# An embedding bag: each gather of a tile waits for the landing of the gather two places ahead

## The edit

Inside a tile, gather `l` (from the third on) waits until gather `l - 2` has landed. The landings of even and odd gathers count on two semaphores of the buffer, so that each wait names one gather. VectorE works out for each tile how many landings each of the two has had before it (`arrived`) and after it (`arrival`), and waits for both before it sums. A tile now has at least two gathers. The first two gathers of a tile don't wait for a landing.

```diff
--- before.py
+++ after.py
@@ -36,6 +36,11 @@
 BUFFERS = 8
 SLOTS = BUFFERS // 2
 PUT_AT = 2
+
+def turn(l):
+    return l % 2
+
+
 
 
 PARTED_AT = {0: 9, 1: 13, 2: 17, 3: 21, 4: 25, 5: 29}
@@ -101,7 +106,7 @@
     assert TILES % BUFFERS == 0 and BUFFERS % 2 == 0 and BODIES > 1
     assert J % CHUNKS == 0 and GROUPS * GROUP >= HALF and PER_CHUNK % 2 == 0 and CHUNKS * PER_CHUNK == LAST
     assert STAGES % AHEAD == 0 and P_COLUMNS % 2 == 0 and L < 32 and LAST_BAGS == 4 and 2 * EVICTIONS % SETS == 0
-    assert TRIO * L <= 64 and WIDE <= 512 and HALF == 2 * P and 2 * PARTS * E <= 512
+    assert L % 4 == 0 and TRIO * L <= 64 and WIDE <= 512 and HALF == 2 * P and 2 * PARTS * E <= 512
     assert (M - 1) * V + J * P <= F * V and F * V + SKIP < 1 << 24
 
     table_rows = tables.rearrange("f v e -> (f v) e")
@@ -155,7 +160,8 @@
         place_now = sb("place_now", [P, BUFFERS], I32)
         rank = sb("rank", [P, TILES], I32)
         depth = sb("depth", [P, TILES], I32)
-        arrival = sb("arrival", [P, TILES], I32)
+
+        arrived, arrival = (sb(name, [P, 2, TILES], I32) for name in ("arrived", "arrival"))
         is_nan = sb("is_nan", [P, max(BLOCKS, SLOTS) * E], U8)
 
         FIRST_HALVES = slice(0, 2)
@@ -190,7 +196,10 @@
         before = piece(L + 1, F32)
         shift = piece(L + 1, F32)
         below = piece(L + 1, F32)
-        rank_f, depth_f, arrival_f = piece(TILES, F32), piece(TILES, F32), piece(TILES, F32)
+        rank_f, depth_f = piece(TILES, F32), piece(TILES, F32)
+
+        runs_f = until[:, 4 * TILES:(4 + L // 4) * TILES].rearrange("p (t q) -> p t q", t=TILES)
+        turn_f, arrival_f = (until[:, 2 * x * TILES:2 * (x + 1) * TILES].rearrange("p (x t) -> p x t", x=2) for x in range(2))
         halves = piece(P + L + 1).bitcast(F16)
         tri, has_sum, before_h = halves[:, 0:2 * P], halves[:, 2 * P:2 * P + L + 1], halves[:, 2 * P + L + 1:2 * (P + L + 1)]
 
@@ -234,8 +243,9 @@
         records_ready = sem("records_ready")
         records_out = sem("records_out")
         depths_ready = sem("depths_ready")
+        scanned = sem("scanned")
         buffer_ready = [sem(f"buffer_ready{k}") for k in range(BUFFERS)]
-        rows_in = [sem(f"rows_in{k}") for k in range(BUFFERS)]
+        rows_in = [[sem(f"rows_in{k}_{x}") for x in range(2)] for k in range(BUFFERS)]
         fill_begun = sem("fill_begun")
         added = sem("added")
         gathered_ready = sem("gathered_ready")
@@ -401,15 +411,21 @@
 
                 pool.wait_ge(buffer_ready[k], b * 32 + 32)
                 pool.sem_inc(fill_begun, 1)
-                n = pool.value_load(depth[0:1, bass.ds(b + column(k), 1)], min_val=1, max_val=L)
+                n = pool.value_load(depth[0:1, bass.ds(b + column(k), 1)], min_val=2, max_val=L)
+                landed = [pool.value_load(arrived[0:1, x, bass.ds(b + column(k), 1)], min_val=0, max_val=16 * L * BODIES)
+                          for x in range(2)]
                 with ExitStack() as deeper:
                     for l in range(L):
-                        if l:
+                        if l > 1:
                             deeper.enter_context(pool.If(n > l))
+                        x = turn(l)
+                        if l > 1:
+                            pool.wait_ge(rows_in[k][x], landed[x] + 16 * sum(turn(i) == x for i in range(l)))
+                            pool.sem_inc(fill_begun, 1)
                         nc.gpsimd.indirect_dma_start(
                             out=rows[:, k, l * E:(l + 1) * E], out_offset=None, in_=table_rows,
                             in_offset=bass.IndirectOffsetOnAxis(ap=row_now[:, k, l:l + 1], axis=0),
-                            bounds_check=last_row, oob_is_err=False).then_inc(rows_in[k], 16)
+                            bounds_check=last_row, oob_is_err=False).then_inc(rows_in[k][x], 16)
 
             def put(b, x):
 
@@ -635,11 +651,21 @@
                 step(nc.vector.tensor_tensor(fits, below[:, 1:L + 1].unsqueeze(1).to_broadcast([P, TILES, L]),
                                              last_rank.unsqueeze(2).to_broadcast([P, TILES, L]), ALU.is_le))
                 step(nc.vector.tensor_reduce(out=depth_f, in_=fits, axis=AX_X, op=ALU.add))
-                step(nc.vector.tensor_scalar(depth_f, depth_f, 1.0, None, ALU.max))
+                step(nc.vector.tensor_reduce(out=runs_f, in_=fits.rearrange("p t (q x) -> p t q x", x=4)[:, :, :, 1::2],
+                                             axis=AX_X, op=ALU.add))
+                step(nc.vector.tensor_reduce(out=turn_f[:, 1, :], in_=runs_f, axis=AX_X, op=ALU.add))
+                step(nc.vector.tensor_scalar(depth_f, depth_f, 2.0, None, ALU.max))
+                step(nc.vector.tensor_scalar(turn_f[:, 1, :], turn_f[:, 1, :], 1.0, None, ALU.max))
+                step(nc.vector.tensor_copy(depth[:], depth_f))
+                step(nc.vector.tensor_tensor(turn_f[:, 0, :], depth_f, turn_f[:, 1, :], ALU.subtract))
                 for k in range(BUFFERS):
                     mine = slice(column(k), column(k) + BODIES)
-                    nc.vector.tensor_tensor_scan(arrival_f[:, mine], depth_f[:, mine], depth_f[:, mine], 0.0, ALU.add, ALU.max)
-                step(nc.vector.tensor_copy(depth[:], depth_f))
+                    for x in range(2):
+                        nc.vector.tensor_tensor_scan(arrival_f[:, x, mine], turn_f[:, x, mine], turn_f[:, x, mine], 0.0,
+                                                     ALU.add, ALU.max).then_inc(scanned, 1)
+                dve.wait_ge(scanned, 2 * BUFFERS)
+                step(nc.vector.tensor_tensor(turn_f, arrival_f, turn_f, ALU.subtract))
+                step(nc.vector.tensor_scalar(arrived[:], turn_f, 16.0, None, ALU.mult))
                 step(nc.vector.tensor_scalar(arrival[:], arrival_f, 16.0, None, ALU.mult))
                 dve.sem_inc(depths_ready, 1)
 
@@ -765,8 +791,10 @@
                 if b and k % SLOTS == 0:
 
                     dve.wait_ge(gathered_stored[k // SLOTS], 16 * SLOTS * b)
-                rows_then = dve.value_load(arrival[0:1, column(t):column(t) + 1], min_val=16, max_val=16 * L * BODIES)
-                dve.wait_ge(rows_in[k], rows_then)
+                rows_then = [dve.value_load(arrival[0:1, x, column(t):column(t) + 1], min_val=16, max_val=16 * L * BODIES)
+                             for x in range(2)]
+                for x in range(2):
+                    dve.wait_ge(rows_in[k][x], rows_then[x])
                 nc.vector.tensor_reduce(out=gathered[:, k * E:(k + 1) * E],
                                         in_=rows[:, k, :].rearrange("p (l e) -> p e l", e=E),
                                         axis=AX_X, op=ALU.add)
```

## What the kernel has to compute

```python
flat = tables.reshape(F_ * V_, E_)                       # F 32, V 12500, E 64
emb = flat[ids + arange(F_)[None, :, None] * V_]         # ids (512, 32, 20)
mask = (arange(20) < lengths[..., None])
out = nan_to_num(einsum('bfle,bfl->bfe', emb, mask).reshape(512, 32 * 64))
```

## The kernel as it stood

| | |
|---|---|
| median of three runs | 1786.61 us |
| profiled execution, its own time | 1785.37 us |
| its span in the trace | 1783.6 us |
| busy: PE / DVE / ACT / POOL | 1033.6 / 869.0 / 763.2 / 699.2 us |
| mean granted TensorE clock | 0.772 of full |
| gathers issued by GpSimd | 576, 576.9 us busy |
| VectorE idle ahead of a one-hot, releaser "remote" | 588.5 us in 73 waits |
| ScalarE idle ahead of saving counts, releaser "remote" | 457.6 us in 61 waits |

### One profiled run, no edit

How to read it: one execution, slowest core, us unless ns; L and a number is a source line. 1 busy time by engine, 2 the same in 40 slices (tenths; PEclk the granted TensorE clock), 3 DMA queues, 4 the chain that set the end, 5 groups by cost and what they waited for, 6 DMA issues and landing times.

```text
span 1783.6 us, 26781 instructions
## 1 busy us (share of the span) xinstructions
PE 1033.6 (58%) x9041; PEld 853.7 (48%) x9041; DVE 869.0 (49%) x2698; ACT 763.2 (43%) x1117; POOL 699.2 (39%) x706
## 2 busy tenths in 40 slices
PE   3366008585545917558564683645746638466897
PEld 1255007464434706446443572534635527355687
DVE  9253006464435716536343562535625627345684
ACT  4245006353333706335442552434624517254773
POOL 4714760433354271443445325254144342544100
PEclk9578559797677958769677796777867859688899
DMA  3302112141221313132213232231313213131220
GB/s 130 126 24 70 24 21 66 40 128 30 75 75 38 115 40 107 34 87 82 81 41 89 61 103 58 61 85 46 107 20 94 80 28 99 52 98 57 69 75 10
DMA packets 69227, 121.49 MB, mean 68 GB/s; under 512 B 33985, under 2 KB 35750, under 8 KB 69152
## 3 DMA queue, kind: packets, MB, share of 16 engines
q1 hardware_dynamic: 45936, 99.21, 17.4%
q0 software_dynamic: 22016, 20.93, 6.0%
q10 hardware_dynamic: 1200, 0.67, 0.1%
HBM read 79.67 MB, written 4.80 MB: 47 GB/s over the span
## 4 chain that ended last, share of the span: by engine, by line
PE 41%; another core or an unknown queue 35%; DVE 9%; ACT 8%; issue 7%; POOL 0%; DVEq 0%; POOLq 0%
PE sums L507 25%; PE pairs L497 10%; PE rest L525 5%; ACT counts L452 4%; DVE onehot_j L714 3%; ACT table L464 2%; DVE gathered L770 2%; DVE onehot_p L712 1%; ACT table L468 1%; ACT rest L460 1%; DVE table L731 0%; DVE counts L613 0%; DVE onehot_j L700 0%; DVE onehot_p L698 0%
## 5 line engine op out<-in xcount | busy, mean ns | idle before, releaser
L409 POOL DMA_INDIRECT rows<-tables,row_now x576 | 576.9, 1001 | 607.9 <-issue 607.9
L452 ACT ACTIVATE counts<-pairs 128x588 int16<-128x588 f32 (+1 forms) x792 | 504.2, 650 | 722.6 <-remote 457.6
L507 PE MATMUL sums<-table,counts 128*128 128x192 bf16 x7056 | 796.7, 262 | 17.9 <-issue 17.9
L507 PEld LDWEIGHTS sums<-table,counts 128*128 128x128 fp8e3 x7056 | 674.8, 103 | 74.4 <-issue 14.5
L712 DVE TENSOR_TENSOR onehot_p<-ramp,p_of 128x256 bf16<-128x256 f16 x756 | 218.1, 288 | 874.1 <-remote 588.5
L497 PE MATMUL pairs<-onehot_j,onehot_p 128*128 128x294 bf16 x1548 | 358.0, 315 | 435.6 <-ACT counts L452 277.3
L714 DVE TENSOR_SCALAR onehot_j<-ramp,j_of,worth 128x296 bf16<-128x296 f16 x1512 | 470.7, 352 | 0.0
L497 PEld LDWEIGHTS pairs<-onehot_j,onehot_p 128*128 128x128 bf16 x1548 | 153.3, 102 | 531.4 <-issue 245.4
L525 PE MATMUL rest<-table,minus_eye 128*128 128x448 bf16 x432 | 135.6, 398 | 278.0 <-ACT table L464 174.0
L419 POOL DMA_INDIRECT out_gathered<-gathered,place_now x56 | 59.1, 1055 | 421.5 <-DVE gathered L743 408.6
L525 PEld LDWEIGHTS rest<-table,minus_eye 128*128 128x128 bf16 x432 | 31.3, 101 | 305.3 <-ACT table L464 187.4
(11 more groups left out here) (61 smaller groups left out, 78.9 us busy)
## 6 DMA issues: line engine op xcount, KB each, us to landing
table<-tables SPq DMA_DIRECT2D x126, 448.0 KB
rows<-zeros SPq DMA_DIRECT2D x56, 640.0 KB
rows<-tables,row_now POOLq DMA_INDIRECT x576
out_counted<-pooled SPq DMA_DIRECT2D x108, 21.0 KB
sorted_records<-records,rank POOLq DMA_INDIRECT x56
row_now<-sorted_records SPq DMA_DIRECT2D x56, 10.5 KB
out_gathered<-gathered,place_now POOLq DMA_INDIRECT x56
rows<-lookup_ids SPq DMA_DIRECT2D x1, 731.0 KB, 7.7
```

The lines of the kernel that those rows point to most:

```text
L409: nc.gpsimd.indirect_dma_start(out=rows[:, k, l * E:(l + 1) * E], out_offset=None, in_=table_rows, in_offset=bass.IndirectOffsetOnAxis(ap= ...
L452: nc.scalar.activation(dst, src, ACT.Copy).then_inc(counts_saved, 1)
L507: last = nc.tensor.matmul(sums[h][:, k * PARTS * E:(k + 1) * PARTS * E], counts[h][:, j, :, k], parts[:, :, j, :, 1], start=(j == 0 and k ...
```

## On the chip

Faster: a run takes 22.5% less time than it did.

With the change the kernel takes 1381.37 us, the median of nine runs (1378.36 to 1392.44), against 1786.54 us before: a ratio of 0.7746, with a 95% interval of 0.7724 to 0.7768. The profiled execution took 1388.7 us, its span is 1386.9 us, and the mean granted TensorE clock in it is 0.871 of full instead of 0.772.

What follows compares the result with a forecast made beforehand. The gathers were taken to become the limit: start at about 155 us, 576 x 2.2 = 1267 us, some 75 us for stores, end near 1500 us, some 30 us after; near 1530 us, range 1390 to 1790 us.

Steps and rivals of the forecast that it cites:

- GpSimd's room: On GpSimd: 608 us idle ahead of gathers, taken as spare time for the slower issuing of gathers.
- 2.2 us for a gather under the wait: In GpSimd's gathers: estimated pace after the change, in place of 1.3 us; 576 gathers make 1267 us.
- an end of the gathers near 1500 us: On GpSimd: start at about 155 us, 1267 us of gathers and some 75 us for 56 stores.
- a landing of 3 to 3.5 us: In the gathers: time from issue to landing expected after the change, against a median of 5.3 us before.
- half a landing: In the pace of gathers under the wait: one of two parts, at most, of the estimated 2.2 us.
- half an issue: In the pace of gathers under the wait: the other part, at most, with an issue of 1.3 us.
- backlog of landings: In gather bursts: about four gathers out at once, up to seven, with something small other engines need behind them.
- the forecast's burst: Burst of 20 gathers, 734.87 to 760.7 us: VectorE idle for 5.46, 12.67 and 6.77 us, 25 us together.
- the stalls that survive: In the unnamed waits: if about 40% survive the change, the counting side comes to 1410 us, still below the gathers.
- the counting side without stalls: The kernel's counting work without unnamed waits: about 1784 - 624 = 1160 us, so the gathers become the limit.
- The alternative of 1900 us: In gather bursts: stalls last while any gather is under way, giving about 1900 us; chance of slower by over 0.2%: 0.21.

## Review

### Why the prediction was wrong, and where it was right

**The main cause.** Before the change, GpSimd issued indirect gathers at 1.30 us each in long unbroken rows, and while it did so TensorE's semaphore signals reached the other engines late, up to 66 us after the matmul that raised them. VectorE, ScalarE and SyncE stood still, and TensorE soon after them. VectorE's waits for a releaser that the profile can't name, which are this kind, came to 588.5 us. With the change the gathers stand 1.95 us apart at the mean, with breaks of about 1 us in them, and these waits fall to 57.7 us; the kernel goes from 1786.54 to 1381.37 us. The change without its wait, with all the rest of it, took 1778.61 us against 1768.6 us, so the wait is the whole gain. It works by the time that it puts between gathers, and not by the landing that it asks for: with a pause after every second gather in place of the wait the kernel took 1384.89 us, and in the kernel before, the gather two places ahead had already moved its last packet in 95% of cases when the next was issued.

**Right: the stalls belong to the bursts of gathers, and the gathers become the limit.** The forecast read from the chain (35% for an unnamed releaser) and from one burst that closely issued gathers hold up all other engines, and that after the change the end would be set by the pace of the gathers. Both hold: the chain after has 30% DMA, 17% GpSimd and 2% unnamed (34% is time without a named cause), and VectorE idles 339.6 us ahead of its sums of rows. Of the 608 us ahead of gathers that the forecast took for GpSimd's room, 169 us were the steady 0.30 us between gathers; there was room enough all the same.

**Wrong in size: the pace of the gathers, which made the miss.** The forecast took 2.2 us for a gather under the wait, 1267 us for 576 of them, and an end of the gathers near 1500 us. Measured were 1.95 us and a last gather at 1349.1 us. That difference of 151 us is the whole miss: 1530 forecast, 1381 measured, and the range ended at 1390; the end behind the last gather was 38 us where the forecast had 30. The 2.2 us rested on a landing of 3 to 3.5 us, a guess at what would be left of the landings in a view that gives 2.4, 5.3 and 9.1 us (least, median, most). That view holds no gather at all. It counts DMAs whose landing the profile could pair, and in the tile of gathered rows these are four, the first loads of the lookups, of 2.4, 2.9, 7.7 and 9.1 us; 5.3 is the middle of those four. After the change the same line still reads 2.6, 5.2 and 8.9 us:

```profile
DMA to landing us min/median/max: 2.6/5.2/8.9
```

The packets of GpSimd's queue, 32 for each indirect DMA, tell the true time: before the change the last packet of a gather ends 2.18 us after its issue at the median and 2.28 us at the 90th percentile, in the midst of bursts, and for the last gather of a tile the last landing signal on record comes at 2.23 us. The page "DMA: Bandwidth & Descriptors" of the Trainium skill, in "Anatomy of one DMA — SWDGE (gpsimd) path", gives about 2.0 us as the fixed cost of a DMA issued from GpSimd; the 2.23 us of the trace lies close to it. After the change two gathers of a tile that lie two places apart start 3.52 us apart at the median: 2.51 us until the last landing signal on record of the earlier one, and 1.01 us more until the later one starts. Half of that is 1.76 us a gather; breaks between tiles and slower gathers (last packet at 3.18 us at the 90th percentile) bring the mean to 1.95. In the forecast's terms, half a landing was 1.25 us and not 1.5 to 1.75, and half an issue 0.5 us and not 0.65.

**Wrong in mechanism: there was no backlog of landings.** The forecast held that four to seven gathers were out at once and that something the other engines need sits behind them. With 2.18 us for a gather and one each 1.30 us, fewer than two were out at the mean. Nor do the waits begin only when some gathers are out: the first of the three in the forecast's burst, 5.46 us up to 740.50 us, begins at 735.04 us, 0.17 us after the first gather. Four stores of GpSimd, from 729.67 us on and equally close, stand ahead of it. Three runs show what it is instead. With a wait for GpSimd's own queue, and none for a landing, but the pace kept at 1.31 us, the kernel took 1723.93 us and VectorE's unnamed waits stayed at 571.5 us: a short queue helps little. With a pause of 1.39 us after every second gather, and again no landing waited for, it took 1384.89 us with 60.9 us of such waits: no landing need be waited for. With 0.6 us of memsets between gathers and no pause, the waits fell to 40.5 us, though at 2.07 us a gather the time was 1638.77 us: GpSimd need not stop either. What counts is how closely the gathers are issued and for how long. Waits after every four gathers gave 1416.89 us, after every eight 1621.59 us, with the same 1.30 us inside a group.

**Wrong in size, at no cost: the stalls that survive.** The forecast let 40% survive; VectorE's unnamed waits kept 57.7 of 588.5 us, 10%. Of these 40.7 us lie in the first 150 us, before any gather: there GpSimd issues 56 indirect stores of its lookup records one behind the other, which the change leaves as they were. After 150 us, 571.8 us fell to 17.0 us, 3%. This did not move the end, since the gathers set it; the 1160 us that the forecast gave to the counting side without stalls is in no run. The alternative of 1900 us (stalls as long as any gather is under way) is empty: gathers were under way for 785 us before and 1060 us after, while the stalls all but went. Its price had no working either; 624 us of stalls stretched from 1.3 to 2.2 us a gather, on top of 1160 us, would be some 2200 us.

**Left out: the clock.** With its stalls TensorE lost its clock as well. From 160 to 300 us the granted clock is 0.60 of full before and 0.96 after, between the two levels of 1.2 and 2.4 GHz, and over the whole span the busy time of TensorE's matmuls falls from 1033.6 to 977.3 us for the same 9041 of them. The first row is of the kernel before, the second of the kernel after (window, PE, PEld, DVE, ACT, POOL busy, granted clock, DMA share, GB/s):

```profile
160.00:300.00 140.00, 38.29 (x320) 31.37 (x321) 26.27 (x89) 25.19 (x37) 77.61 (x78) 0.60 0.14 29
```

```profile
160.00:300.00 140.00, 126.74 (x1216) 108.12 (x1214) 108.71 (x351) 98.82 (x148) 77.38 (x74) 0.96 0.33 94
```

In this stretch GpSimd is as busy in both, and issues 78 and 74 instructions, yet TensorE does four times the work.

**What stays open.** Why TensorE's signals, and not those of VectorE or ScalarE, wait while gathers go out closely is not shown by any run; nor is the spacing at which it begins. For even spacing it lies between 1.35 us, where most of the loss is still there (1685.96 us against 1768.6 us), and 2.07 us, where after 150 us VectorE has no unnamed wait left. No run parts the spacing from the number of gathers under way at once, which falls with it, or changes what a gather moves. The ends of matmuls in a trace are modelled, but TensorE had started later instructions (at 741.29 us in the burst looked at) while the signal was out. Some semaphore records are missing from a trace, so the lateness of a single signal is less certain than the sums.

### What to carry to other kernels

When several engines start again in the same instant after a wait whose releaser has no name, look for the one signal that all of them wait for, and for what another engine, which shares no data with them, was doing meanwhile. A row of small indirect DMAs issued back to back by GpSimd can stop a kernel that doesn't use their data: try spacing them, in pairs with about a microsecond between, as long as their deadline allows, and weigh the spacing against the gathers' own total, which soon becomes the limit. Before a landing time goes into a sum, make sure which DMAs are in it.

### What the runs showed of the hardware

- While GpSimd issues indirect DMAs of 128 rows of 256 bytes each 1.30 us, semaphore increments of TensorE's matmuls become visible late: after 150 us they held back 83 of ScalarE's 792 saves, for 506 us together, one of them 66 us after its matmul. At a gather each 2.07 us one save is held back, for 1.6 us.
- Waits of the same kind stand beside stores: in the first 150 us, in which GpSimd issues no gather but 56 indirect stores one behind the other, VectorE has unnamed waits of 16.7 us in the kernel before, 40.7 us in the kernel after and 40.5 us in the one with a gather each 2.07 us. No run changed these stores.
- The harm grows with the length of the unbroken row: a save was held back in 0.04 of the first 2 us, 0.37 of the next 2 and 0.61 from 6 to 8 us.
- In the same rows the gathers' own data arrive on time, the last packet 2.18 us after the issue, and the DMA engines are far from full: 29 GB/s and a share of 0.14 from 160 to 300 us.
- A one-column memset on GpSimd takes 0.12 us, and four of them fit almost wholly into the 0.30 us between two gathers (pace 1.35 for 1.30 us).
